# Row sums of a quantized softmax: exponents of turned scores and a ones product in place of sixteen exponents with accumulated sums

### What does this kernel compute?

```python
def _fake_quant(x, n_bits, always_zero=False):
    levels = float(2 ** n_bits - 1)
    if always_zero:
        delta = jax.lax.stop_gradient(jnp.max(x) / levels)
        zp = jnp.float32(0.0)
    ...
def _quant_attention(x, ctx, Wq, Wk, Wv, Wo, bo):
    ...
    q = _fake_quant(q, NBITS)
    k = _fake_quant(k, NBITS)
    v = _fake_quant(v, NBITS)
    scale = 1.0 / np.sqrt(HD).astype(np.float32)
    scores = jnp.einsum('bhqd,bhkd->bhqk', q, k) * scale
    probs = jax.nn.softmax(scores, axis=-1)
    probs = _fake_quant(probs, SMBITS, always_zero=True)
    out = jnp.einsum('bhqk,bhkd->bhqd', probs, v)
    out = out.transpose(0, 2, 1, 3).reshape(bsz, sq, D)
    return out @ Wo + bo
```

### What does the change do?

The row sums of this pass are made another way. `scores_all` with queries on the partitions now serve only the maximum, one reduction over all 16 heads. GpSimd writes minus the maximum, as three bf16 parts, into columns D to D+2 of the q blocks of `hd`, whose k blocks hold ones there; these q blocks are turned once more (`mT`), and a second set of score products with keys on the partitions (`score_t`, contracting D+3 rows) gives scores with the maximum already taken off. ScalarE takes their exponents 8 heads at a time, into `P` in f32 with no bias and no accumulator. TensorE sums over the keys (the partitions) with a product of ones (128 x 32) and `P`, four products into four groups of 32 output partitions of one bank; ScalarE copies that bank to `sT`, TensorE turns it, and VectorE keeps one column of each group. The third clip moves from GpSimd to VectorE, `hd` and `kT` get four buffers, and the pipeline is unrolled by four. In the diff, the SyncE program (loads one tile earlier, the same transfers) is left out.

```diff
--- before
+++ after
@@ -311,7 +311,7 @@
         qkv_out = count("qkv_out")
         clip_lo, clip_hi, ints = count("clip_lo"), count("clip_hi"), count("ints")
         bias_up = count("bias_up", 2)
-        summed = count("summed", 2)
+        summed = count("summed")
...
@@ -1952,58 +1952,95 @@
 
 
         def row_sums(const, parts):
+
+            def rounds(eng, body):
+
+                def flags(i):
+                    return [0 <= i + d < B for d in (4, 3, 2, 1, 0, -1)]
+                for i in range(-4, 4):
+                    body(i, i % 4, *flags(i))
+                with eng.Fori(0, (B - 8) // 4) as r:
+                    for u in range(4, 8):
+                        body(r * 4 + u, u % 4, True, True, True, True, True, True)
+                for i in range(B - 4, B + 1):
+                    body(i, i % 4, *flags(i))
+
             with ExitStack() as st:
                 nat = sb(st, "nat", [128, 2, 3 * C])
-                hd = sb(st, "hd", [128, 2, 3 * H, HP], BF16)
-                qT = sb(st, "qT", [128, 2, 4, 128], BF16)
-                kT = sb(st, "kT", [128, 2, 4, 128], BF16)
-                negm = sb(st, "negm", [128, 2, 16])
-                bias = sb(st, "bias", [128, 2, 16])
-                rsum = sb(st, "rsum", [128, 2, 16])
-                junk = sb(st, "junk", [128, 16, 128], BF16)
+                hd = sb(st, "hd", [128, 4, 3 * H, HP], BF16)
+                qT = sb(st, "qT", [128, 4, 128], BF16)
+                kT = sb(st, "kT", [128, 4, 4, 128], BF16)
+                mT = sb(st, "mT", [128, 4, 128], BF16)
+                left = sb(st, "left", [128, 4, 4])
+                P = sb(st, "P", [128, 2, 16, 128])
+                ones = sb(st, "ones", [128, HP])
+                sT = sb(st, "sT", [128, 512])
                 sums = sb(st, "sums", [128, B, 16])
                 negs = sb(st, "negs", [128, B, 16])
+
+                def at(ap, i):
+
+                    r = ap[:, i:i + 1, :] if type(i) is int else ap[:, bass.ds(i, 1), :]
+                    return r.rearrange("p a (j c) -> p (a j) c", c=4)
 
...
                     @block.gpsimd
                     def _(g):
+                        g.memset(ones[:], 1.0)
                         link(g, g.memset(hd[:], 0.0))
                         link(g, g.memset(hd[:, :, H:2 * H, D:D + 3], 1.0))
 
-                        def body(i, u, N, F, S, A, T_):
-                            if F:
-                                g.wait_ge(*qkv_in.after(i + 2))
+                        def body(i, z, N4, N, F, S, A, T_):
+                            k, y = i + 1, (z + 1) % 4
+                            if N:
+                                g.wait_ge(*qkv_in.after(i + 3))
                                 hold(g)
-                                for m in range(3):
-                                    r = nat[:, u, C * m:C * m + C]
+                                for m in range(2):
+                                    r = nat[:, (z + 1) % 2, C * m:C * m + C]
                                     last = g.tensor_scalar(r, r, const[:, 3 + m:4 + m], const[:, 8 + m:9 + m], ALU.mult, ALU.max)
                                 last.then_inc(clip_lo.up(), 1)
-                        sweep(g, body)
+                            if S:
+                                col = hd[:, y, 0:H, D:D + 3].rearrange("p (c j) d -> p j c d", j=4)
+                                g.wait_ge(*maxed_all.after(k))
+                                hold(g)
+                                g.wait_ge(*qk_turned.after(k))
+                                hold(g)
+                                g.wait_ge(*qkv_out2.after(k))
+                                hold(g)
+                                g.tensor_copy(col[:, :, :, 0], at(negs, k)).then_inc(part1.up(), 1)
+                                g.wait_ge(*part1.after(k))
+                                hold(g)
+                                g.tensor_tensor(left[:], at(negs, k), col[:, :, :, 0], ALU.subtract).then_inc(part2.up(), 1)
+                                g.wait_ge(*part2.after(k))
+                                hold(g)
+                                g.tensor_copy(col[:, :, :, 1], left[:]).then_inc(part3.up(), 1)
+                                g.wait_ge(*part3.after(k))
+                                g.tensor_tensor(col[:, :, :, 2], left[:], col[:, :, :, 1], ALU.subtract).then_inc(parted.up(), 1)
+                        rounds(g, body)
 
                     init = step_n[0]
 
@@ -2011,111 +2048,140 @@
                     def _(v):
                         v.wait_ge(step, init)
 
-                        def maximum(i, u, h):
-                            v.wait_ge(*scores.after(i, h))
-                            if h == 0 and later(i, 2):
-                                v.wait_ge(*sums_kept.after(i - 2))
-                            sc = ps[:, 2 * h:2 * h + 2, :].rearrange("p b (c k) -> p b c k", k=128)
-                            v.tensor_reduce(negm[:, u, 8 * h:8 * h + 8].rearrange("p (b c) -> p b c", c=4), sc, X, ALU.max,
-                                            negate=True).then_inc(maxed.up(), 1)
-                            v.wait_ge(*maxed.after(i, h))
-                            v.tensor_scalar(bias[:, u, 8 * h:8 * h + 8], negm[:, u, 8 * h:8 * h + 8], const[:, 6:7], None,
-                                            ALU.mult).then_inc(bias_up.up(), 1)
-
-                        def body(i, u, N, F, S, A, T_):
-                            k, w = i + 1, 1 - u
-                            if A:
-                                maximum(i, u, 0)
+                        def body(i, z, N4, N, F, S, A, T_):
+                            k = i + 1
                             if S:
-                                v.wait_ge(*qk_turned.after(k))
-                                if later(k, 2):
-                                    v.wait_ge(*scores.after(k - 2))
-                                v.tensor_copy(kT[:, w].rearrange("p c q -> p (c q)"), psb(5)[:, 0:512]).then_inc(k_up2.up(), 1)
-                            if A:
-                                maximum(i, u, 1)
-                            if F:
-                                j = i + 2
+                                v.wait_ge(*scores_all.after(k))
+                                v.tensor_reduce(at(negs, k), ps[:, 0:4, :].rearrange("p j (c k) -> p j c k", c=4), X, ALU.max,
+                                                negate=True).then_inc(maxed_all.up(), 1)
+                            if N:
+                                j = i + 3
+                                v.wait_ge(*qkv_in.after(j))
+                                r = nat[:, (z + 1) % 2, 2 * C:3 * C]
+                                v.tensor_scalar(r, r, const[:, 5:6], const[:, 10:11], ALU.mult, ALU.max).then_inc(clip_v.up(), 1)
                                 v.wait_ge(*clip_lo.after(j))
                                 for m in range(3):
-                                    r = nat[:, u, C * m:C * m + C]
+                                    r = nat[:, (z + 1) % 2, C * m:C * m + C]
+                                    if m == 2:
+                                        v.wait_ge(*clip_v.after(j))
                                     last = v.tensor_scalar(r, r, const[:, 11 + m:12 + m], MAGIC, ALU.min, ALU.add)
                                 last.then_inc(clip_hi.up(), 1)
                                 v.wait_ge(*clip_hi.after(j))
-                                if later(j, 2):
-                                    v.wait_ge(*qk_turned.after(j - 2))
-                                    v.wait_ge(*qkv_out2.after(j - 2))
-                                v.tensor_scalar(hd[:, u, :, 0:D], nat[:, u, :].rearrange("p (h d) -> p h d", d=D), MAGIC, None,
-                                                ALU.subtract).then_inc(ints.up(), 1)
+                                if later(j, 4):
+                                    v.wait_ge(*top_turned.after(j - 4))
+                                    v.wait_ge(*qkv_out2.after(j - 4))
+                                v.tensor_scalar(hd[:, (z + 3) % 4, :, 0:D], nat[:, (z + 1) % 2, :].rearrange("p (h d) -> p h d", d=D),
+                                                MAGIC, None, ALU.subtract).then_inc(ints.up(), 1)
                             if T_:
-                                v.wait_ge(*summed.after(i - 1))
-                                if type(i) is int:
-                                    v.tensor_copy(sums[:, i - 1, :], rsum[:, w, :])
-                                    v.tensor_copy(negs[:, i - 1, :], negm[:, w, :]).then_inc(sums_kept.up(), 1)
-                                else:
-                                    v.tensor_copy(sums[:, bass.ds(i - 1, 1), :], rsum[:, w:w + 1, :])
-                                    v.tensor_copy(negs[:, bass.ds(i - 1, 1), :], negm[:, w:w + 1, :]).then_inc(sums_kept.up(), 1)
-                        sweep(v, body)
+                                v.wait_ge(*o_turned.after(i - 1))
```

(154 more changed lines are left out.)

### What does the profiler show before the change?

The page is one execution under the profiler, slowest core; times in us unless marked ns, Lnnn a source line. Parts: engine busy times, 40 slices in busy tenths (PEclk is TensorE's granted clock), DMA queues, the critical chain, the costliest instruction groups (busy, mean ns, idle before and its releaser), DMA issues. The chain is left out here.

```text
span 7785.2 us, 175567 instructions
## 1 busy us (share of the span) xinstructions
PE 6061.6 (78%) x58872; PEld 3909.2 (50%) x58872; DVE 4178.9 (54%) x7888; ACT 3570.7 (46%) x9034; POOL 2375.7 (31%) x3452
## 2 busy tenths in 40 slices
PE   4788878887887989999999772247783237699999
PEld 3555545553334667777777541124452114344454
DVE  4388867776884124343433557667566767511111
ACT  0266634444553124443444339976327986411111
POOL 0277645554552000000000445521345531111110
PEclk9899989996556999999999995569995559899999
DMA  4400011110002531111111123322233322200000
GB/s 137 149 0 0 0 43 44 44 44 17 0 0 75 193 108 37 36 37 40 36 37 37 77 90 112 110 75 72 92 132 108 112 88 71 68 10 9 9 9 12
DMA packets 354139, 461.53 MB, mean 59 GB/s; under 512 B 120064, under 2 KB 229696, under 8 KB 353760
## 3 DMA queue, kind: packets, MB, share of 16 engines
q1 hardware_dynamic: 330464, 433.68, 18.2%
q10 hardware_dynamic: 23552, 26.23, 0.9%
HBM read 264.71 MB, written 195.05 MB: 59 GB/s over the span
## 5 line engine op out<-in xcount | busy, mean ns | idle before, releaser
L2068 ACT ACTIVATE junk<-ps,bias,const 128x128 bf16<-128x128 f32 x2048 | 959.3, 1332 | 6.2 <-DVE bias L2022 6.2
L2068 ACT ACTIVATION_READ_ACCUMULATOR junk<-ps,bias,const 128x1 f32 x2048 | 937.2, 1078 | 0.0
L2097 PE MATMUL ps<-kT,qT 32*128 32x128 bf16 x2048 | 157.7, 302 | 673.7 <-ACT qT L2081 440.1
L2004 POOL TENSOR_SCALAR nat<-nat,const 128x288 f32<-128x288 f32 x384 | 544.6, 1427 | 408.0 <-DMA nat<-qkv_dram 392.7
L2332 PE MATMUL ps<-actT,wu 128*128 128x512 f32 x1152 | 515.9, 600 | 3.4 <-ACT actT L2314 3.4
L2305 ACT ACTIVATE gel<-ps,bu 128x512 f32<-128x512 f32 x144 | 92.0, 684 | 808.1 <-PE ps L2339 808.1
L2097 PEld LDWEIGHTS ps<-kT,qT 32*128 32x128 bf16 x2048 | 88.5, 124 | 742.8 <-ACT junk L2068 700.3
L2618 POOL COPY row<-x 128x288 f32 (+1 forms) x128 | 54.8, 429 | 1295.2 <-PE ps L2730 1294.8
L2019 DVE TENSOR_REDUCE negm<-ps 128x8 f32<-128x1024 f32 x256 | 313.5, 1225 | 253.8 <-PE ps L2097 253.8
L348 POOL TENSOR_TENSOR row<-row,gain 128x288 f32<-128x288 f32 x320 | 254.2, 794 | 527.4 <-DVE row L343 527.4
L2671 ACT ACTIVATE P<-ps 128x2048 f32<-128x2048 f32 x128 | 240.4, 1878 | 352.3 <-PE ps L2714 352.3
(11 more groups left out here) (286 smaller groups left out, 15752.7 us busy)
## 6 DMA issues: line engine op xcount, KB each, us to landing
qkv_dram<-nat SPq DMA_DIRECT2D x128, 432.0 KB, 2.4
nat<-qkv_dram SPq DMA_DIRECT2D x128, 432.0 KB, 3.3
q_dram<-hd SPq DMA_DIRECT2D x128, 384.0 KB, 2.4
v_dram<-vs SPq DMA_DIRECT2D x64, 512.0 KB, 3.6
hd<-q_dram SPq DMA_DIRECT2D x128, 256.0 KB, 2.6
hv<-v_dram SPq DMA_DIRECT2D x128, 136.0 KB
v_dram<-vs ACTq DMA_DIRECT2D x32, 512.0 KB, 3.2
hd<-v_dram SPq DMA_DIRECT2D x64, 256.0 KB, 2.7
```

What stands on the lines that cost most here:

```text
L2004: last = g.tensor_scalar(r, r, const[:, 3 + m:4 + m], const[:, 8 + m:9 + m], ALU.mult, ALU.max)
L2068: last = act.activation(junk[:, n, :], ps[:, 2 * h + b_, 128 * c:128 * c + 128], ACT.Exp, bias=bias[:, u, n:n + 1], scale=const[:, 6:7], a ...
L2097: last = pe.matmul(ps[:, j, 128 * c:128 * c + 128], qT[r, u, c, :], kT[r, u, c, :], start=True, stop=True, skip_group_check=True)
```

### What were the times without the change?

| what | value |
|---|---|
| time, median of 3 | 7784.55 us (7783.2 to 7786.44) |
| profiled execution | 7787.0 us, span 7785.2 us, mean granted TensorE clock 0.861 |
| busy | PE 6061.6 us (78%), PEld 3909.2 (50%), DVE 4178.9 (54%), ACT 3570.7 (46%), POOL 2375.7 (31%) |
| the two stretches with `row_sums` exponents | from about 4663 to 5145 us and from about 5890 to 6374 us |
| 200 us in the first of them (4800 to 5000) | PE 57.7 us, DVE 140.5, ACT 200.0, POOL 116.4, granted clock 0.50 |
| GpSimd clip L2004, 128x288 | 1427 ns each, 3 a tile |
| ScalarE copies of 128x512 out of PSUM, in the attention pass | f32 586 ns, bf16 571 ns |

### What was predicted before the run?

ScalarE set the row-sums pace at 7.5 us a tile; afterwards no engine fills the period and chains bound it, the longer about 6.0 us. 128 x 1.5 = 190 us less gives 7595 us, between 7530 and 7770.

### What happened to the run time?

The edit saved 1.0% of the run time.

The changed kernel takes 7710.0 us (median of 4, 7697.1 to 7714.4) where the kernel before, beside it, takes 7785.5 us: a ratio of 0.990 (95% interval 0.989 to 0.991), so 75 us less. The forecast was 190 us less. The direction was right; the size was missed by more than half.

The account below looks back on a forecast made before the run.

Parts of the forecast that it names:

- the forecast 6.0: Row-sums pass: new period of a tile in us, taken from the longer of two chains, against 7.5 us before.
- its price: ScalarE in the row sums: two exponents of 1.115 us and four copies of about 0.58 us, about 4.5 us a tile.
- 4.3 us of work in a 6 us period: TensorE in the row sums: sixteen more score products, overlapping sums and eight turns, about 4.3 us a tile.
- its strongest way to slower: TensorE stays at half speed in the row sums: 8.6 us of work, period about 9 us, 7975 us; slower overall 0.17.
- the case that was to cost 190 us: Row sums with TensorE at half speed: period about 9 us a tile, kernel 7975 us; chance of slower overall 0.17.
- the chain on ScalarE: Row sums: turned copy 0.6, scores 0.8, exponent or sums 1.8, sums copy 0.6, exponent 1.1, two copies 1.15: about 6.0 us.
- the loop scores, maximum, parts, turn: Row sums: scores 0.5, maximum 2.45, GpSimd's parts about 1.5, turn 0.3, with hand-overs about 5.5 us a tile.
- The forecast's second chain: Row sums, on ScalarE: turned copy, scores, exponent or sums, copy of sums, second exponent, two copies; about 6.0 us a tile.
- the estimate was 1 to 2 us: TensorE's sums in the row sums: four column groups should overlap, 1 to 2 us against 3.6 us one behind the other.

### Why the forecast had the direction and missed the size

**Main cause.** The change does replace the work that bounded the pass, but TensorE's clock stays at half speed in it, and there a tile takes 6.83 us on average in place of the forecast 6.0. Over 128 tiles that is 106 us of the 115 us that were missing. What shows it is a run with useless work added: two f32 products per tile on TensorE took the granted clock of the pass from 0.53 to 1.00, the tile from 6.83 to 5.7 us and the kernel from 7710.0 to 7569.0 us.

**ScalarE was the bound, and its price was right.** Before, the sixteen exponents with their accumulator reads kept it busy without a gap, 7.5 us a tile. After, it is busy 4.4 us a tile (64 us in 100, 6.83 us each); 4.5 had been forecast, and the wide exponent takes 1116 ns where 1115 had been read in the attention.

**The step that failed: full clock was taken as the likeliest case.** The forecast gave TensorE 4.3 us of work in a 6 us period and summed its chains at full clock. It had one row on either side, the feed-forward at 84% busy and 0.50, the attention at 78% and 1.00, and gave no reason for the second. TensorE staying at half speed, which it named as its strongest way to slower, is what happened. Busy share does not tell the level: in the changed kernel 84% busy came with 0.53 and, with the products added, 80% with 1.00, since the same work is busy for longer at half clock. In 5.0 us of the changed kernel at full clock (4921 to 4926 us) TensorE is busy for 3.13 us. Why the clock stays down in this pass and not in the attention is open: the runs show that more TensorE work raises it, and no run separates the amount of work from its kind or from the waits between. The Trainium skill (TensorE: Matmul & The Clock Gate, The HAM clock gate) says "the default state is throttled, and activity releases the throttle"; the run with added products agrees, 0.53 to 1.00 with nothing changed but TensorE's own program. The changed kernel itself stayed at 0.53 with TensorE 84% busy.

**Half clock was also priced wrongly, too high.** It was put at 9 us a tile and 7975 us, slower than before, by doubling 4.3 us of TensorE work. Measured: about 5.8 us of TensorE busy time per tile (84.45 us in 100), and 6.95 us a tile. The work had been put too high: with the two products it is 4.56 us of busy time a tile at full clock, 3.4 us without their 1.14. And not all of it doubles: eight turned-score products take 0.40 us at full clock and 0.61 at half, the sums 1.06 and 1.94. So the case that was to cost 190 us still gained 75, and that the kernel is faster at all owes something to luck: at the clock that it met, the forecast had expected it to be slower. No case that the forecast priced comes out at 7710 us.

**The period is set by chains, as forecast, but not by the chain that was taken.** No engine is full at either clock. At full clock the forecast of 6.0 us met 5.6 to 5.9, in part by luck. The 6.0 was that of the chain on ScalarE; with the two products and one part of the maximum for three a tile took 5.4 us, so that chain needs no more than that. What sets the period at full clock is the loop scores, maximum, parts, turn, forecast at 5.5 with the parts at 1.5 us, which took 2.0 (4923.66 to 4925.66 us). It is shown by TensorE's 1.30 us wait for the last part, and by the 38 us that came back when GpSimd wrote one part for three at full clock. At half clock that loop is off the path: the same edit left the kernel at 7699.9 us, its runs (7697.9 to 7703.2) inside those of the changed kernel (7697.1 to 7714.4). There a chain through TensorE and ScalarE rules: the sums (1.94 us), their copy, the turns of q and k, the turns of the sums (1.06), VectorE's copy of them, the turns of the maxima, their copy, the turned scores. The forecast's second chain had neither the three groups of turns nor VectorE's copy in it. The turned sums and the turned maxima also share a PSUM bank: the turns of the maxima wait until VectorE has copied the turned sums of an earlier tile out of it (0.45 us idle at half clock). What that sharing alone costs was not measured.

**The sums overlap, as estimated.** Eight f32 instructions of 512 columns into four column groups take 1.06 us at full clock, where one such instruction in the last feed-forward (granted clock 0.97) takes 448 ns of busy time, 3.6 us for eight; the estimate was 1 to 2 us. The Trainium skill (TensorEngine Tiling (Array Packing), Key Properties) says that tiles of the array operate independently and can run products in parallel; the trace agrees. Still, at half clock they are the longest link: with P and the ones in bf16 the pass gained 0.8 us a tile and the kernel took 7609.4 us.

### What carries over to other kernels?

A change that hands work to a TensorE that was idle and at half clock must be priced at both levels, link by link, because the level afterwards can decide more than the work does: here it was worth 141 us, where the change itself gave 75. The busy share of neighbouring stretches does not tell the level (84% at 0.50, 78% at 1.00), and half clock itself raises it; a run with useless TensorE work added told here whether the clock is what holds the pass. Where the period is set by hand-overs in a ring, look which link waits at each level before shortening one: the same cut of GpSimd's work was worth nothing measurable at half clock and 0.3 us a tile at full clock.

### What did the runs show of the hardware that was not expected?

- More work made the kernel faster: 1.14 us of unused f32 products a tile, 141 us less. With twice as many it was still 80 us below the changed kernel.
- The changed pass changes level by itself: about 7 us at 1.00 in each 68 us of its first stretch (90 to 130 us in the second), the rest at 0.50, with the same instructions. What brings the spells about was not found.
- GpSimd's small operations differ: of its two copies of 16 numbers a row into bf16 columns, the one from `negs` takes 314 ns and the one from `left` 599 ns in the same window (4800 to 5000 us). The cause was not looked for.
